# Graph attention on eight cores: three value tiles of the first sample inside the slots, and a new slot plan

**Profiler page.** The page is one execution under the profiler, slowest core; times in us unless marked ns, Lnnn a source line. Parts: engine busy times, 40 slices in busy tenths (PEclk is TensorE's granted clock), DMA queues, the critical chain, the costliest instruction groups (busy, mean ns, idle before and its releaser), DMA issues.

```text
span 229.3 us, 4647 instructions; the slowest of 8 cores (225.7 to 229.3 us)
## 1 busy us (share of the span) xinstructions
PE 212.9 (93%) x1478; PEld 161.0 (70%) x1478; DVE 169.6 (74%) x438; ACT 154.2 (67%) x361; POOL 94.2 (41%) x101
## 2 busy tenths in 40 slices
PE   7999999997996999999999996899999997998994
PEld 7988888765655886687668664776686665676774
DVE  2862048999997569958977898369969998657463
ACT  2357267567957586898878869756689679858320
POOL 2545633079208701494467409920665090111000
PEclk9999999997697999999999999589999999999999
DMA  6995985785654783195789678998380899500013
GB/s 150 319 265 133 195 244 200 177 209 130 153 124 98 179 200 79 34 214 134 171 185 209 180 165 169 211 286 206 91 204 33 189 230 229 178 1 3 0 50 136
DMA packets 17783, 36.48 MB, mean 159 GB/s; under 512 B 3552, under 2 KB 3808, under 8 KB 17632
## 3 DMA queue, kind: packets, MB, share of 16 engines
q1 hardware_dynamic: 17760, 36.19, 64.0%
HBM read 10.49 MB, written 2.10 MB: 55 GB/s over the span
## 4 chain that ended last, share of the span: by engine, by line
PE 72%; DVE 15%; issue 6%; ACT 5%; POOLq 0%; POOL 0%; DVEq 0%; ACTq 0%
PE proj_ps L497 23%; PE s_ps L601 12%; PE t_ps L609 11%; PE o_ps L645 10%; PE proj_ps L576 6%; DVE ring L741 5%; PE o_ps L654 3%; DVE turned L753 3%; ACT ring L903 2%; PE s_ps L576 2%; PE s_ps L497 2%; ACT pT L909 1%; PE t_ps L619 1%; DVE stats L696 1%; PE s_ps L515 1%
## 5 line engine op out<-in xcount | busy, mean ns | idle before, releaser
L903 ACT ACTIVATE ring<-ring,neg_max 128x512 f32<-128x512 f32 x128 | 92.0, 719 | 32.6 <-DVE neg_max L741 32.3
L741 DVE CUSTOM_DVE_ANT_0 ring<-s_ps,adj_sb 128x512 f32<-128x512 f32 x128 | 84.0, 677 | 17.5 <-PE s_ps L601 17.5
L601 PE MATMUL s_ps<-qk_stack 96*128 96x512 f32 x128 | 59.0, 476 | 3.2 <-DVE neg_max L741 3.2
L609 PE MATMUL t_ps<-ident,ring 128*128 128x128 f32 x288 | 45.7, 284 | 6.8 <-ACT pT L909 5.9
L609 PEld LDWEIGHTS t_ps<-ident,ring 128*128 128x128 f32 x288 | 36.2, 146 | 18.4 <-ACT ring L903 9.4
L753 DVE STREAM_TRANSPOSE turned<-ring 128x512 f32<-128x512 f32 x56 | 38.0, 697 | 0.0
L758 DVE COPY pT<-t_ps 128x512 f32<-128x512 f32 x25 | 17.3, 690 | 23.7 <-PE t_ps L609 23.5
L601 PEld LDWEIGHTS s_ps<-qk_stack 96*128 96x128 f32 x128 | 24.4, 197 | 14.6 <-DVE neg_max L741 9.0
L1036 POOL COPY swapped<-turned 32x1024 f32<-32x1024 f32 x28 | 29.0, 1037 | 2.8 <-POOL oT_lo L1011 0.5
L909 ACT ACTIVATE pT<-t_ps 128x512 f32<-128x512 f32 x39 | 22.6, 580 | 6.6 <-PE t_ps L609 6.6
L903 ACT ACTIVATION_READ_ACCUMULATOR ring<-ring,neg_max 128x1 f32 x128 | 24.1, 189 | 0.0
(11 more groups left out here) (114 smaller groups left out, 364.1 us busy)
## 6 DMA issues: line engine op xcount, KB each, us to landing
qk_stack<-qk_parts SPq DMA_DIRECT2D x96, 128.0 KB, 2.4
swapped<-turned SPq DMA_DIRECT2D x84, 128.0 KB, 2.4
rows<-in_x SPq DMA_DIRECT2D x8, 256.0 KB, 5.7
adj_sb<-in_adj SPq DMA_DIRECT2D x8, 256.0 KB, 4.1
v_first<-in_x SPq DMA_DIRECT2D x8, 256.0 KB, 4.9
out<-v_first SPq DMA_DIRECT2D x7, 256.0 KB, 2.9
turned<-in_wv SPq DMA_DIRECT2D x1, 1024.0 KB, 9.1
wo_stage<-in_wo SPq DMA_DIRECT2D x4, 256.0 KB, 6.3
```

Source lines behind the costliest of these rows:

```text
L601: nc.tensor.matmul(s_ps[:, g % (AHEAD + 1), :], stack[:, 0, j, nt * P:(nt + 1) * P], stack[:, 1, j, :], start=True, stop=True).then_inc(sc ...
L609: mm = nc.tensor.transpose(t_bank("p", g)[:, m * P:(m + 1) * P], ring[:, g % RING, m * P:(m + 1) * P], ident[:, :])
L741: nc.vector.tensor_tensor_reduce(ring[:, g % RING, :], s_ps[:, g % (AHEAD + 1), :], adj_sb[:, nt, :], -2.0, 3e38, ALU.add, ALU.min, neg_ma ...
L903: nc.scalar.activation(ring[:, g % RING, :], ring[:, g % RING, :], ACT.Exp, bias=neg_max[:, g % UNITS:g % UNITS + 1], scale=-1.0, accum_ou ...
```

**Starting point.**

| | before |
|---|---|
| median of 3 runs | 230.76 us (230.74 to 230.92) |
| profiled execution, slowest core | span 229.3 us |
| cores 0 to 7, span | 225.7 to 229.3 us, granted clock 0.962 to 0.985 |
| TensorE busy | 212.9 us (93%) |
| VectorE busy | 169.6 us (74%) |
| ScalarE busy | 154.2 us (67%) |
| GpSimd busy | 94.2 us (41%) |
| chain that ended last | TensorE 72%, VectorE 15%, issue 6%, ScalarE 5% |
| adjacency tile, issue to landing | 4.1 us median |

**Reference program.**

```python
h = jnp.maximum(_layernorm(x, axis=-1), 0.0)
q, k, v = split_heads(h @ Wq.T), split_heads(h @ Wk.T), split_heads(h @ Wv.T)
a = jnp.einsum('bhnd,bhmd->bhnm', q, k) * D ** -0.5 + (adj + adj)[:, None]
row_nonzero = jnp.any(a != 0, axis=-1, keepdims=True)
p = jax.nn.softmax(jnp.where(row_nonzero, a, -jnp.inf), axis=-1)
p = jnp.where(jnp.isnan(p), 0.0, p)
o = jnp.einsum('bhnm,bhmd->bhnd', p, v).transpose(0, 2, 1, 3).reshape(B, N, D)
out = x + o @ Wo.T
```

**Change tried.** Tile (0, 0) of the values is still made ahead of the slots; (0, 1), (0, 2) and (0, 3) get entries in `V_PLAN`. TensorE issues the projection shares of a slot in the order of their first slots, not by kind. All plan tables get other numbers; VectorE makes two instead of three of the eight copies in each of the first seven groups of 16 units, and seven instead of eight in the last. ScalarE copies transposed probabilities ahead of the slot's exponential, not behind it. The split of the rest of the query weights moves from GpSimd to VectorE. SyncE issues its loads in another order. Some waits are added or made finer for the new order.

```diff
@@ -33,45 +33,57 @@
 
 FIRST_SLOT = -AHEAD - 1
 
-BLOCK_LAGS = (4, 4, 4, 3, 3, 3, 2, 2)
-
-COPIES_BY_VECTOR = (1, 4, 6)
-LAST_COPIES_BY_VECTOR = (1, 3, 5, 7, 9, 11, 13, 14)
-
-
-QK_PLAN = {(0, 1): ((-3, (6, 4, 2), 0, 1), (-1, (3, 4, 5), 2, 3)),
-           (0, 2): ((2, (5, 4, 3), 5, 13), (4, (2, 4, 5, 1), 8, 14)),
-           (0, 3): ((9, (9, 3), 16, 26), (10, (1, 3, 3, 3, 2), 18, 27)),
-           (1, 0): ((32, (1, 3, 3, 4, 0, 0, 1), 39, 42), (38, (1, 0, 1, 4, 5, 1), 44, 45)),
-           (1, 1): ((51, (1, 0, 0, 2, 0, 0, 5, 4), 59, 60), (59, (3, 3, 3, 2, 1), 64, 64)),
-           (1, 2): ((63, (2, 3, 2, 3, 2), 68, 75), (67, (3, 0, 0, 2, 0, 0, 5, 2), 75, 79)),
-           (1, 3): ((89, (2, 5, 2, 3), 93, 94), (92, (0, 3, 3, 3, 2, 1), 98, 98))}
-
-V_PLAN = {(1, 0): (26, (8, 4), 28), (1, 1): (28, (2, 3, 3, 2, 2), 33),
-          (1, 2): (43, (1, 3, 3, 3, 2), 48), (1, 3): (48, (3, 3, 2, 4), 52)}
-
-O_PLAN = {(0, 0): (80, (5, 4, 3), 84), (0, 1): (83, (5, 0, 0, 2, 0, 0, 4, 1), 91),
-          (0, 2): (98, (4, 5, 0, 0, 2, 0, 0, 1), 106), (0, 3): (105, (4, 4, 3, 1), 109)}
-
-LAST_O_PLAN = {0: (114, 116, 123, 128), 1: (119, 121, 124, 132), 2: (125, 126, 133, 134), 3: (125, 127, 138, 140),
-               4: (131, 131, 135, 141)}
-
-NORM_PLAN = ((9, 13), (10, 14), (11, 15), (12, 16))
-
-HT_PLAN = ((19, 20, 21), (20, 21, 22), (22, 23, 24), (23, 24, 25))
-
-WEIGH_BLOCKS_AT, WEIGH_AT, WEIGH_LAST_AT = 13, 8, 5
-
-FINISH_AT = {"invert": 4, "spread": 7, "copy": 8, "normalise": 9, "round": 9}
-FINISH_LAST_AT = {"invert": 4, "spread": 5, "copy": 6, "normalise": 7, "round": 7, "split": 8}
-
-ROUND_WO_AT = (53, 54, 77, 78)
-
-KEEP_AT = 10
+BLOCK_LAGS = (3, 3, 4, 4, 3, 2, 1, 2)
+
+COPIES_BY_VECTOR = (1, 2)
+LAST_COPIES_BY_VECTOR = (5, 8, 9, 11, 12, 13, 14)
+
+
+QK_PLAN = {(0, 1): ((3, (6, 5, 1), 6, 6), (-1, (4, 3, 1, 0, 4), 4, 4)),
+           (0, 2): ((7, (2, 4, 2, 4), 11, 15), (5, (9, 2, 1), 8, 12)),
+           (0, 3): ((14, (1, 8, 3), 17, 22), (12, (9, 3), 14, 28)),
+           (1, 0): ((25, (2, 3, 4, 0, 2, 0, 1), 32, 51), (31, (4, 1, 0, 5, 0, 0, 0, 2), 39, 46)),
+           (1, 1): ((53, (2, 0, 10), 56, 56), (49, (1, 0, 5, 4, 2), 54, 54)),
+           (1, 2): ((73, (2, 6, 0, 0, 4), 78, 78), (63, (2, 3, 0, 1, 0, 0, 0, 6), 71, 71)),
+           (1, 3): ((81, (1, 0, 0, 0, 4, 7), 87, 96), (77, (6, 0, 3, 3), 81, 91))}
+
+V_PLAN = {(0, 1): (-3, (12,), 0),
+          (0, 2): (-3, (5, 0, 7), 0),
+          (0, 3): (10, (7, 0, 5), 13),
+          (1, 0): (21, (4, 1, 2, 4, 1), 26),
+          (1, 1): (38, (2, 4, 0, 6), 42),
+          (1, 2): (41, (2, 0, 0, 2, 0, 4, 2, 2), 49),
+          (1, 3): (56, (3, 1, 0, 4, 0, 4), 62)}
+
+O_PLAN = {(0, 0): (87, (5, 2, 3, 2), 91),
+          (0, 1): (90, (1, 0, 0, 1, 1, 3, 2, 0, 4), 99),
+          (0, 2): (99, (1, 0, 0, 1, 3, 5, 2), 106),
+          (0, 3): (105, (4, 1, 0, 0, 4, 0, 0, 0, 3), 114)}
+
+LAST_O_PLAN = {0: (113, 119, 123, 131),
+               1: (115, 122, 123, 131),
+               2: (125, 127, 133, 134),
+               3: (129, 129, 139, 145),
+               4: (128, 129, 134, 145)}
+
+NORM_PLAN = ((8, 10), (9, 10), (11, 14), (11, 18))
+
+HT_PLAN = ((16, 16, 18), (18, 18, 19), (18, 19, 21), (20, 23, 23))
+
+WEIGH_BLOCKS_AT, WEIGH_AT, WEIGH_LAST_AT = 13, 6, 4
+
+FINISH_AT = {'invert': 4, 'spread': 6, 'copy': 7, 'normalise': 9, 'round': 9}
+FINISH_LAST_AT = {'invert': 4, 'spread': 5, 'copy': 6, 'normalise': 7, 'round': 7, 'split': 8}
+
+ROUND_WO_AT = (65, 67, 75, 86)
+
+KEEP_AT = 13
 
 WARM_UP = 11
 
 KEEP_WARM = (1, 7, 3, 3)
+
+
 
 
 def graph_attention(nc, x, adj, wq, wk, wv, wo, out):
@@ -307,13 +319,14 @@
         bank_order = []
         for nt in range(2):
             bank_order += [("h", 0, nt)]
-        bank_order += [("v", 0, nt) for nt in range(NT)]
+        bank_order += [("v", 0, 0)]
         planned = [(slots[0], ("q" if n == 0 else "k", *at)) for at, both in QK_PLAN.items() for n, slots in enumerate(both)]
         planned += [(slots[0], ("v", *at)) for at, slots in V_PLAN.items()]
         planned += [(slots[0], ("o", *at)) for at, slots in O_PLAN.items()]
         planned += [(slots[0], ("h", 1, nt)) for nt, slots in enumerate(HT_PLAN)]
         planned += [(LAST_O_PLAN[nt][0], ("o", 1, nt)) for nt in range(2)]
-        bank_order += [tile for _, tile in sorted(planned)]
+        products = [tile for _, tile in sorted(planned)]
+        bank_order += products
 
         def bank_freed(kind, s, i):
 
@@ -441,48 +454,52 @@
             load_qk("q", wq, 0, 1, w_first_in["q"])
             load_qk("k", wk, 0, 1, w_first_in["k"])
             load_v()
+            load_adj(0, 0)
             load_qk("q", wq, 1, CHUNKS, w_in["q"])
             load_qk("k", wk, 1, CHUNKS, w_in["k"])
-            load_adj(0, 0)
             fill_stack(0, 0)
-            for nt in range(1, NT):
-                load_adj(0, nt)
-
             sp.wait_ge(hT_made, NT)
-            for nt in range(NT):
-                load_x(1, nt)
-            load_wo(0)
-            load_wo(1)
+            load_x(1, 1)
+            load_adj(0, 1)
+            load_x(1, 3)
+            load_adj(0, 3)
+            load_x(1, 0)
+            load_adj(0, 2)
+            load_x(1, 2)
             fill_stack(0, 1)
             exchange(0)
             fill_stack(0, 2)
             exchange(1)
             fill_stack(0, 3)
             exchange(2)
+            load_wo(0)
+            load_adj(1, 0)
             fill_stack(1, 0)
-            load_adj(1, 0)
+            load_wo(1)
             load_adj(1, 1)
             exchange(3)
+            fill_stack(1, 1)
             load_adj(1, 2)
             load_adj(1, 3)
-            fill_stack(1, 1)
             load_wo(2)
+            exchange(4)
+            load_residual(0, 0)
             load_wo(3)
-            exchange(4)
-            for nt in range(NT):
-                load_residual(0, nt)
             fill_stack(1, 2)
+            load_residual(0, 1)
+            exchange(5)
+            load_residual(0, 3)
+            load_residual(0, 2)
             store(0, 0)
-            exchange(5)
-            store(0, 1)
             fill_stack(1, 3)
-            load_residual(1, 0)
             exchange(6)
             store(0, 2)
             store(0, 3)
+            load_residual(1, 2)
+            store(0, 1)
+            load_residual(1, 3)
+            load_residual(1, 0)
             load_residual(1, 1)
-            load_residual(1, 2)
-            load_residual(1, 3)
             for i in range(len(last_out_tiles)):
                 store(1, i)
             for nt in range(NT):
@@ -541,7 +558,7 @@
             def v_rows(s, nt, steps):
                 if steps[0] == 0:
                     pe.wait_ge(*bank_freed("v", s, nt))
-                    pe.wait_ge(hT_lo_done, (s + 1) * NT)
+                    pe.wait_ge(hT_lo_done, s * NT + nt + 1)
                 r = slice(nt * P, (nt + 1) * P)
                 operands = ((lambda k: hT_hi[:, k, r], lambda k: hT_lo[:, k, r]),
                             (lambda k: w_hi["v"][:, k, :], lambda k: w_lo["v"][:, k, :]))
@@ -658,24 +675,19 @@
                 unused_products(KEEP_WARM[nt])
                 transpose_h(0, nt)
             first_qk()
-            for nt in range(NT):
-                v_rows(0, nt, range(STEPS))
+            v_rows(0, 0, range(STEPS))
             for slot in range(FIRST_SLOT, SLOTS + CU + PER):
                 if 0 <= slot + AHEAD < SLOTS:
                     make_scores(slot + AHEAD)
-                for (s, c), both in QK_PLAN.items():
-                    for which, slots in zip("qk", both):
-                        if share(slots, slot):
-                            qk(s, c, which, share(slots, slot))
-                for nt in range(NT):
-                    if slot == HT_PLAN[nt][0]:
-                        transpose_h(1, nt)
-                for (s, nt), slots in V_PLAN.items():
-                    if share(slots, slot):
-                        v_rows(s, nt, share(slots, slot))
-                for (s, nt), slots in O_PLAN.items():
-                    if share(slots, slot):
-                        o_rows(s, nt, share(slots, slot))
+                for kind, s, i in products:
+                    if kind == "h" and slot == HT_PLAN[i][0]:
+                        transpose_h(s, i)
+                    elif kind in "qk" and share(QK_PLAN[s, i]["qk".index(kind)], slot):
+                        qk(s, i, kind, share(QK_PLAN[s, i]["qk".index(kind)], slot))
+                    elif kind == "v" and share(V_PLAN[s, i], slot):
+                        v_rows(s, i, share(V_PLAN[s, i], slot))
+                    elif kind == "o" and s == 0 and share(O_PLAN[s, i], slot):
+                        o_rows(s, i, share(O_PLAN[s, i], slot))
                 for tile, by_chunk in LAST_O_PLAN.items():
                     for c in range(CHUNKS):
                         if by_chunk[c] == slot:
@@ -714,8 +726,12 @@
             def split_w(k):
 
                 dve.wait_ge(w_hi_done[k], 1)
```

(27 more changed lines are left out.)

**Outcome.** Run time went down by 3.9%.

The changed kernel takes 221.85 us (221.19 to 222.31, 4 runs) where the kernel before takes 230.84 us on the same chip: ratio 0.961, 95% interval 0.9585 to 0.9634, 9.0 us less. Times here are medians over all executions; ratios, and means over cores where they are given, leave out executions in which cores of one die ran at a lower clock and took some per cent longer, as happens to any kernel now and then.

The account below looks back on a forecast made before the run. TensorE bounds the chain from 17.77 us, then the stack's transfers; VectorE is full from 40 to 60 us. Sum: 230.8 - 2 - 1.5 + 0.5 = 227.8 us, range 225.2 to 231.0.

Parts of the forecast that it names:

- The start: Before score 0: 29 products instead of 54 on TensorE, so it gets there 5.7 us sooner, at about 24.2 us.
- the stack's transfers: Twelve transfers in SyncE's queue become the limit for the first four scores; score 3 gains some 4 us.
- The second adjacency tile: Load issued only after the stack's transfers; it may cost 1 us of the gain at score 3.
- the credit of 2 us: Gain credited for the earlier start; delayed products must fit VectorE's full stretch, 40 to 60 us, with TensorE 2.5 us free.
- The copies and the order: Eight probability copies moved from VectorE to ScalarE, and ScalarE copying before its exponential: 1.5 us gain together.
- The lags: Shorter turning lags make VectorE wait on exponentials: cost 0.5 us.
- The rival: Copies delay exponentials that VectorE's turns need, and idle TensorE drops the clock twice more: 232.5 us; chance of slower 0.18.

**Why the prediction was wrong: the direction right, the gain three times too small.**

The prediction was 227.8 us; the changed kernel took 221.85 us where the kernel before took 230.84 us (ratio 0.961).

**The main cause of the gain.** The work of TensorE is the same 1478 matmuls; they stand closer together. Two parts of the change show the larger share of it when made together on the kernel before: the first sample's query, key and value tiles laid out anew, and ScalarE's copy of transposed probabilities ahead of the slot's exponential. That kernel took 224.6 us against 230.4 us, ratio 0.9733 (0.9686 to 0.9779), 2.7 of the 3.9 points. Alone, the layout gave 0.9856 and the order 0.9926. In the changed kernel, where the other plans are new too, the order is worth more: with it put back alone, the kernel took 226.55 us, ratio 0.9845 (0.9756 to 0.9935), against 0.961. The rest was seen only with the full set of plans. With the second sample's and the output tables put back, and with them the order of loads, the kernel took 231.92 us, ratio 1.0059: tables, loads and GpSimd's places fit each other, and no share can be given to one of them alone. How that rest divides over LayerNorm, lags, loads and tables stays open.

**How much of it is the clock.** TensorE's granted clock is a small part of the whole gain and a larger one of the parts'. Its mean over cores and executions was 0.978 to 0.982 in the kernel before, 0.988 with the order alone, 0.989 with the layout alone, 0.996 with both, and 0.986 in the changed kernel. So cores are compared at one clock. Those with 0.983 to 0.986 had a mean span of 226.5 us before, 225.1 us with the order alone, 224.0 us with the layout alone and 218.6 us in the changed kernel: 1.4, 2.5 and 7.9 us less. With both parts nearly every core had 0.99 or more. There the mean span is 220.8 us against 225.5 us before on that chip, 4.7 us less, and the changed kernel's is 217.1 us. At one clock, then, the two parts give rather more than half of the gain, and the rest of the change the other 3.8 us, although it ran at a lower clock than the two parts.

**The start: right.** The prediction had 25 of 54 products leave the way to the first score, which would come at about 24.2 us, and then the stack's transfers as the limit, at 23.5, 25.4, 27.4 and 29.3 us. The scores came at 24.52, 25.82, 28.70 and 29.63 us. The stack is filled by twelve transfers, of which each score of the first four needs three more. The third score is later than they are, since seven value products and four key products stand ahead of it in TensorE's program. The second adjacency tile was to cost about 1 us; it cost VectorE 1.41 us.

**What the new layout is worth: the credit of 2 us was for the wrong thing and too small.** Of a lead of some 4 us at the fourth score (3.7 us measured on VectorE) the prediction credited 2 us, since the delayed products had to go into VectorE's full stretch. The early start by itself is worth less than that: with the three value tiles ahead of the slots again, all else as changed, the first unit came 4.5 us later, the lead was gone at the 17th unit, and the kernel took 222.76 us, ratio 0.9667 (0.9576 to 0.9758), so 0.6% at the most likely, perhaps nothing, and hardly more than 1.5%. The new layout of all the first sample's tiles is worth more: alone it took 228.26 us against 231.6 us, 3.3 us less, 2.5 us at one clock. The stretch from 40 to 80 us shows where. TensorE's idle time and lost clock there fell from 9.7 to 4.7 us (mean over the cores) in the changed kernel, and to 4.8 us with the layout alone, while they rose by 1.6 us ahead of it. On the slowest cores, from 40 to 60 us, where the prediction saw 2.5 us of free TensorE and 2.6 us of lost clock, they fell only from 5.1 to 3.7 us; from 60 to 80 us, for which it credited nothing, they fell from 4.7 to 1.3 us.

**The copies and the order: the term that failed most.** The prediction credited 1.5 us to both together: fewer copies on VectorE, and copies ahead of exponentials. The move of eight copies showed no gain in the time: added to the two main parts it led from 0.9733 to 0.9762, within their intervals (two chips, each against its own kernel before). The mean span of the cores fell by 0.9 us with it, so that part of the credit may have been about right. The order gave 1.7 us alone (0.9926 of 230.8 us), some 2.8 us on top of the new layout (0.9856 to 0.9733), and about 5.4 us in the whole (0.961 against 0.9845, give or take 2.1 us; 4.7 us at a clock of 0.983 to 0.986). Its wait was in plain sight: on core 1 transposes waited 5.7 us for ScalarE's copies in the kernel before and none in the changed one. Alone it pays less, because TensorE next waits for VectorE: with the order alone the wait for ScalarE's copies fell from 5.7 to 2.2 us, and those for VectorE to have read scores or made copies rose from 4.2 to 7.0 us. Taking part of a wait of one engine as its worth is a guess in either direction; what stands behind it decides.

The Trainium skill, on the page "Perfetto Trace Analysis", section "Tensor Engine Instruction (MATMUL, LD_WEIGHTS)", says that ScalarE and VectorE work strictly first in, first out. This case's trace agrees: on core 1 of the kernel before, ScalarE idled 0.70 us for VectorE's maximum, began that exponential at 82.41 us and only at 83.14 us the copy behind it, whose transposes had ended by 82.42 us; and exchanging the two statements alone took 3.5 us out of TensorE's wait for such copies.

**The lags: the cost did not come.** The prediction charged 0.5 us because VectorE's block transposes, with shorter lags, would wait for exponentials. On core 1 they wait 0.6 us in the changed kernel and 1.0 us before. VectorE's new waits are others, 2.4 us on that core for the exchange of turned blocks.

**The tail and the second sample: left out.** The prediction had no term for them. From 150 us to the end TensorE idled 6.5 us before and 3.4 us after; with the lost clock the mean over the cores fell from 7.1 to 3.9 us. It was 5.9 us with the layout and the order made together on the kernel before, so some 2 us of this needed the other plans.

**The rival: wrong.** The prediction's way to end slower had copies delay exponentials and the clock drop twice more. The mean granted clock over the cores rose from 0.976 to 0.981 between the two profiled executions, an estimated 1.2 us of span, and the kernel with the two parts alone had the highest clock of all.

**What to carry to other kernels.**

Where one engine carries 93% of the span, sum its idle time and lost clock over all stretches and ask of each part of a change which of these it could give back; a change that touches every table must have a term for every stretch. An engine's program order is a cost by itself: put the ready instruction that frees another engine's buffer ahead of one that still waits. An old table put back into a new plan is not a clean experiment unless the queue of loads and the places of the helpers go back with it; with the old tables and the new order of loads the kernel took 248.78 us, ratio 1.0761, where the changed one has 0.961. And where a part raises the clock, compare cores at one clock before its gain is set against the whole.

**What the runs showed of the hardware that had not been expected.**

A load in SyncE's program is late if an instruction ahead of it waits or takes long to issue. With the second sample's tables put back, the second tile of Wo was issued at 115.27 us, behind twelve transfers of a stack fill that took 8.38 us to issue, and held ScalarE's rounding. The last adjacency tiles were issued from 145.96 us, behind a fill for which the queue had waited 6.5 us and then issued for 8.33 us, and VectorE waited for them (the waits of ScalarE and VectorE on core 1: us in total, times, longest; below them the queue):

```profile
ACT wv_hi L873 <- DMA wo_stage<-in_wo: 12.2, 2, 8.0
...
DVE ring L750 <- DMA adj_sb<-in_adj: 6.4, 2, 4.8
...
106.84 8.38 SPq L429 DMA_DIRECT2D qk_stack<-qk_parts  x12
115.27 0.58 SPq L400 DMA_DIRECT2D wo_stage<-in_wo  x1
...
137.58 8.33 SPq L429 DMA_DIRECT2D qk_stack<-qk_parts  x12
145.96 1.06 SPq L388 DMA_DIRECT2D adj_sb<-in_adj  x2
```

The Trainium skill, "DMA: Bandwidth & Descriptors", section "Anatomy of one DMA — SWDGE (gpsimd) path", says that DMA engines do not wait for semaphores and that any such wait happens on the sequencer that issues, ahead of dispatch. SyncE's queue in this trace agrees: the adjacency tile of 145.96 us was not yet issued while the queue waited for the fill's split, and it landed 3.41 us after its issue.
